# One attention and feed-forward block on eight cores: the value matmuls of key tiles 3 and 2 are issued two steps later, beside those of key tile 1

### What is the reference?

```python
x = x + layernorm(attn(layernorm(x)))
x = x + layernorm(ffn(layernorm(x)))

def attn(x):                       # x: 512 tokens x 128, H = 16 heads, HD = 8
    q, k, v = heads(x @ qkv_w.T + qkv_b)
    q, k = rope(q), rope(k)
    scores = einsum('bhid,bhjd->bhij', q, k) * HD ** -0.5
    attn = softmax(where(causal, -inf, scores))
    return einsum('bhij,bhjd->bhid', attn, v) @ proj_w.T + proj_b

def ffn(x):                        # hidden width 512
    h = silu(lin(x, w1, s1)) * lin(x, w2, s2)
    h = gelu(lin(h, h1, sh1))
    h = gelu(lin(h, h2, sh2))
    return lin(h, w3, s3)
```

### Which lines change?

The first two entries of `PV_LAGS` go from 23 to 25. For unit `u` the value matmuls of key tiles 3 and 2 are then issued in step 11`u` + 25 in place of step 11`u` + 23, directly ahead of those of tile 1. Matmuls, operands, banks and waits are the same; the order of TensorE's instructions is what differs. For unit 6 the two steps are 89 and 91, one on each side of the branch.

```diff
 EXP_LAG = 15
 M_LAG = 13
-PV_LAGS = (23, 3), (23, 2), (25, 1), (29, 0)
+PV_LAGS = (25, 3), (25, 2), (25, 1), (29, 0)
 ROWS_LAG, TURN_LAG, NORM_LAG = 30, 31, 31
```

### Where does the old version spend its time?

One profiled execution on the slowest core, in us unless ns is written; L12 is line 12 of the kernel. 1 busy time (PEld: TensorE's weight loads), 2 busy tenths in 40 slices (PEclk: granted clock), 3 DMA queues, 4 the chain that ended last, 5 costly groups with the idle time before them and its releaser, 6 DMA issues.

```text
span 180.3 us, 2860 instructions; the slowest of 8 cores (177.6 to 180.3 us)
## 1 busy us (share of the span) xinstructions
PE 153.4 (85%) x902; PEld 106.6 (59%) x902; DVE 128.8 (71%) x471; ACT 115.5 (64%) x227; POOL 74.8 (42%) x110
## 2 busy tenths in 40 slices
PE   3828969968998999999899887299999998999960
PEld 3714846457864577666666454165558876778850
DVE  3593779894978979797975979205966963937874
ACT  4209568956489787778677657056646469883830
POOL 8455950866762141414115681241655255020202
PEclk9985987985599999999999999659999999999998
DMA  4997000211011020202011000000000000000012
GB/s 123 213 307 246 0 2 0 62 33 29 0 32 26 5 58 4 58 0 58 0 33 33 0 4 0 7 0 0 0 0 4 0 0 0 0 2 4 27 31 58
DMA packets 4944, 6.57 MB, mean 36 GB/s; under 512 B 832, under 2 KB 3520, under 8 KB 4928
## 3 DMA queue, kind: packets, MB, share of 16 engines
q1 hardware_dynamic: 4496, 5.91, 12.0%
q10 hardware_dynamic: 432, 0.46, 0.9%
HBM read 4.01 MB, written 0.52 MB: 25 GB/s over the span
## 4 chain that ended last, share of the span: by engine, by line
PE 53%; ACT 15%; DVE 14%; issue 9%; POOL 5%; DMA 3%; POOLq 1%; DVEq 0%; ACTq 0%
PE banks L576 10%; PE banks L592 9%; PE banks L611 9%; PE banks L643 7%; PE banks L644 6%; PE banks L496 4%; DVE banks L1116 3%; PE banks L518 3%; DMA x_sb<-x 3%; DVE xn L1045 2%; PE banks L498 2%; PE banks L490 2%; POOL rstd L377 2%; DVE work L1173 2%; ACT work L845 2%
## 5 line engine op out<-in xcount | busy, mean ns | idle before, releaser
L1116 DVE CUSTOM_DVE_ANT_0 banks<-banks,later 128x128 f32<-128x128 f32 (+3 forms) x128 | 59.6, 517 | 11.4 <-PE banks L576 11.3
L813 ACT ACTIVATE probs<-banks 128x512 f32<-128x512 f32 (+1 forms) x88 | 46.3, 561 | 16.9 <-PE banks L592 16.8
L576 PE MATMUL banks<-alone_all,qT_all 128*128 128x512 f32 (+1 forms) x88 | 40.4, 469 | 3.5 <-DVE rowmax L1116 1.7
L592 PE MATMUL banks<-qT_exp,alone_all 128*128 128x128 f32 (+3 forms) x128 | 37.3, 355 | 4.6 <-issue 4.4
L444 POOL TENSOR_SCALAR_AFFINE_SELECT probs<-probs 128x512 f32<-128x512 f32 x32 | 20.3, 638 | 49.6 <-ACT probs L813 49.6
L576 PEld LDWEIGHTS banks<-alone_all,qT_all 128*128 128x128 f32 x88 | 17.9, 206 | 20.4 <-DVE rowmax L1116 12.5
L592 PEld LDWEIGHTS banks<-qT_exp,alone_all 128*128 128x128 f32 x128 | 25.0, 214 | 8.3 <-issue 6.1
L611 PE MATMUL banks<-probs,v_sb 128*32 128x128 f32 (+3 forms) x256 | 22.9, 453 | 0.9 <-POOL probs L444 0.5
L377 POOL TENSOR_TENSOR rstd<-veps,neg_half 128x4 f32<-128x4 f32 x8 | 8.5, 1061 | 26.9 <-DVE veps L1038 26.9
L1116 DVE DVE_READ_ACCUMULATOR2_ANT rowmax<- 128x1 f32 x128 | 18.0, 141 | 0.0
L644 PE MATMUL banks<-alone_all,w_hi 128*128 128x512 f32 (+1 forms) x48 | 16.4, 357 | 0.0
(11 more groups left out here) (127 smaller groups left out, 267.8 us busy)
## 6 DMA issues: line engine op xcount, KB each, us to landing
ffn_f<-ffn_w SPq DMA_DIRECT2D x4, 704.0 KB, 12.6
alone_all<-kT_flat SPq DMA_DIRECT2D x28, 64.0 KB, 2.0
x_sb<-x SPq DMA_DIRECT2D x2, 256.0 KB, 6.4
out<-x_sb SPq DMA_DIRECT2D x4, 128.0 KB, 1.9
wqkv<-qkv_w ACTq DMA_DIRECT2D x1, 192.0 KB, 4.3
qkvb<-qkv_b ACTq DMA_DIRECT2D x1, 192.0 KB, 6.7
ropes<-rope ACTq DMA_DIRECT2D x1, 64.0 KB, 10.2
wproj<-proj_w SPq DMA_DIRECT2D x1, 64.0 KB, 11.1
```

The lines of the kernel that those rows point to most:

```text
L576: nc.tensor.matmul(banks[:, BANK_S + n % SRING, 0:len(heads) * nk], qT_max[:, u % 2, qt * P:nk], kT[:, u % KRING, heads[0]:heads[-1] + 1, ...
L592: last = nc.tensor.matmul(banks[:, BANK_E + n % ERING, i * nq:(i + 1) * nq], kT[:, u % KRING, head, kt * P:(kt + 1) * P], qT_exp[:, u % 2, ...
L813: nc.scalar.activation(probs[:, kt, heads[0]:heads[-1] + 1, 0:nq], banks[:, BANK_E + n % ERING, 0:len(heads) * nq].rearrange("p (h n) -> p ...
L1116: last = nc.vector.tensor_tensor_reduce(score, score, later[:, (TILES - 1 - qt) * P:], 1.0, MASKED, ALU.add, ALU.max, rowmax[:, b, qt, hea ...
```

### What were the times without the change?

| what | value |
|---|---|
| median of 3 runs | 181.88 us |
| the profiled execution, its own time | 182.01 us |
| span of its slowest core | 180.3 us (cores 177.6 to 180.3) |
| mean granted TensorE clock | 0.910 to 0.936 |
| TensorE (PE) busy | 153.4 us, 85% |
| VectorE (DVE) busy | 128.8 us, 71% |
| ScalarE (ACT) busy | 115.5 us, 64% |
| GpSimd (POOL) busy | 74.8 us, 42% |
| chain that ended last | PE 53%, ACT 15%, DVE 14%, issue 9%, POOL 5%, DMA 3% |
| value matmuls L611 | x256, 22.9 us |

### Faster or slower?

Change in run time: +1.3%.

The change made the kernel slower: 184.17 us (median of 4 runs, 183.87 to 184.56) against 181.86 us (181.54 to 182.2), a ratio of 1.0128 with a 95% interval of 1.0099 to 1.0157, so about 2.3 us.

The account below looks back on a forecast made before the run. The prediction took TensorE as nearly all of the chain between 60 and 97 us, with step 3 held by VectorE's reduction. Its terms, -0.5 + 0.5 - 0.1 - 0.35 + 0.5, came to about 0: 181.9 us, range 181.0 to 182.8.

Parts of the forecast that it names:

- unit 0, ScalarE's chain starts earlier: Unit 0: the transposes move ahead of the value group, and ScalarE's chain, starting at 51.09, may start 0.5 us earlier.
- unit 2, behind a normalisation of the attention: Loop: step 3 waits on VectorE until about 71.3, the joint group ends at 73.3, not 72.8: 0.5 us lost.
- unit 3: Next unit of the loop: VectorE moves on at 79.99, TensorE's step 3 stands at 80.87; 0.1 us gained.
- unit 4, beside the first projection: After the first projection, where other waits hold TensorE: about 0.35 us gained.
- unit 5, hidden by layer-norm work: Unit 5: layer-norm work on VectorE and GpSimd hides the move; no term in the sum.
- unit 6, behind the branch: From 116.08 TensorE is the chain: the group adds 0.63 us, less 0.1 from an earlier branch; +0.5 in the sum.
- Joining saves TensorE 0.36 us a unit: Value groups of tiles 3, 2 and 1: joining saves 0.16 + 0.20 us a unit, 2.9 in all if TensorE alone counted.
- Step 3 waits for VectorE: Step 3's scores wait for VectorE's reduction of step 0's bank; 0.99 us out ahead brings a wait, 0.63 returns behind.
- The gains in the other units: Loop units other than the one losing 0.5 us: 0.1 gained in the next, about 0.35 after the first projection.
- the way to slower: Behind the branch scores take 0.80 us, so the group may cost 1.3; unit 0 gaining nothing, 183.0 us; slower 0.30.

### Why was the prediction wrong?

**The outcome.** The forecast was 181.9 us, no change, with 181.0 to 182.8 as the range; the kernel took 184.17, against 181.86 before. The main cause is that the value matmuls of tiles 3 and 2 moved from ahead of a wait to behind it. The fourth score matmul of a unit (step 3) cannot start until VectorE has reduced the bank of step 0, 1.47 us after VectorE's write of the maxima. What was taken out ahead of it won 0 to 0.47 us a unit, what was put behind it cost 0.65, and the five stretches of the attention loop between those writes grew from 50.59 to 52.06 us. With the move made in units 0 to 5 alone the kernel was 1.0080 times that of before; made in units 6 and 7 alone, where unit 6's group crosses TensorE's branch, it was 1.0070 times; together 1.0128, which is their sum within the intervals.

The terms of the forecast beside what was measured, in us (for units 1 to 5 the growth of the stretch that holds their value groups, for unit 6 that of the time behind the last write):

| term | forecast | measured |
|---|---|---|
| unit 0, ScalarE's chain starts earlier | -0.5 | about -0.1 |
| unit 1 | no term | +0.34 |
| unit 2, behind a normalisation of the attention | +0.5 | +0.65 |
| unit 3 | -0.1 | +0.18 |
| unit 4, beside the first projection | -0.35 | +0.21 |
| unit 5, hidden by layer-norm work | 0 | +0.11 |
| unit 6, behind the branch | +0.5 | +1.1 |

**Joining saves TensorE 0.36 us a unit: the size was nearly right, the use of it almost nil.** The joint group took 1.43 us where two groups had taken 0.79 and 0.78, and one slow score matmul (0.43 for 0.23) went, 0.34 us in all. The Trainium skill, page "TensorEngine Tiling (Array Packing)", section "Key Properties", says that a change of tiling mode drains TensorE; the trace agrees in so far as the first score matmul behind a value group of 32 columns took 0.2 us more. With all three tiles joined ahead of the wait (step 23) the five stretches fell by 0.17 us only: the value group of tile 1 had covered ScalarE's copy of the query transposes, and the exponential scores then started 0.05 us behind that copy in every unit.

**Step 3 waits for VectorE: right.** The prediction gave a loss of 0.5 us for the unit behind a normalisation of the attention; it was 0.65. Step 3 starts 1.47 us after VectorE's write of the maxima in that unit before the change, after it, and with 0.3 us more taken out ahead of it: all that is taken out becomes waiting. TensorE's waits on these reductions rose from 1.2 to 2.2 and then to 4.6 us.

**The gains in the other units: this step failed.** The prediction put unit 1 at nothing without a reason and reckoned with gains of 0.1 us in unit 3 and 0.35 us in unit 4; they lost 0.34, 0.18 and 0.21.

- In units 1 and 3 the limit was VectorE's again, and the prediction had the right rule but too much room above it. Step 3 could come earlier by only 0.35 and 0.52 us (from 1.82 and 1.99 us after the write to 1.47), less than the 0.65 put behind it. For unit 3 the prediction had 0.78 us: it set step 3's time in the chain view, 80.87, against VectorE's in the timeline, where step 3 stands at 80.71, and it took 0.1 us for the handover, which measured 0.2.
- In unit 4 the limit was another, which the prediction had left out: the one bank through which the key transposes of a unit and then the query transposes pass. The query transposes must wait until ScalarE has copied the key transposes out, 0.61 us in the trace; before, the group of tiles 3 and 2, 0.79 us, stood between the two and covered the copy. With the query transposes a step later that wait was gone, step 3 of this unit started 0.76 us earlier, and the stretch fell from 12.41 to 11.92 us although 0.29 us of transposes now stood behind the wait. In unit 3 the copy cost 0.05 us, in the others nothing.

**The gain of 0.5 us in unit 0: this step failed too.** ScalarE's chain did start earlier: on the cores with a granted clock of 0.50 from 42 to 48 us, the slowest among them, 2.5 to 2.6 us after the write of unit 1's maxima where it was 3.1 to 3.3 before. But on these cores the stretch from that write to that of unit 2's maxima went from between 12.0 and 12.3 us to between 11.9 and 12.0, a gain of 0.1 us or so. On the cores with a granted clock of 1.00 from 36 us on it became longer, from 11.06 us (one core) to 11.70 (two). What took the rest of the gain was not looked into.

**Behind the branch: the mechanism was right, the size was not.** Unit 6's group crossed the branch onto the chain. The prediction took 0.63 us for it, less 0.1; the dearer price, 1.3 us, stood only as the way to slower. TensorE runs at a granted clock of 0.50 there, and the group took 2.49 to 2.72 us over the cores where tile 1 alone had taken 1.44, so 1.05 to 1.28 us more. From VectorE's last write of the maxima to the end the time grew by 1.1 us as a median over the cores (67.08 to 68.19), and with the three tiles joined ahead of the branch it fell to 65.85.

### What carries over to other kernels?

Before work is moved on an engine from ahead of a wait to behind it, read how far the waiting instruction stands above the earliest time that its releaser allows (here 1.47 us after VectorE's write). Only that slack can be won, and what is put behind the wait is paid in full. An engine that shows no idle time may have no slack at all: the work ahead of the wait is then a filler, and the wait appears only when the filler leaves. Take all times of such a sum from one view. Look for every buffer that is used twice on either side of the filler (here one bank, beside a ring of three), since the next wait can lie right behind the first. And work that crosses a point where TensorE has stood still is to be priced at the clock granted behind it.

### What did the runs show of the hardware?

At the branch TensorE stood still for 3.25 to 4.45 us on all cores of all traces. Behind it the granted clock was 0.50, not equally long on all cores: in the kernel before until 3.6 to 6.5 us after the first matmul there. The Trainium skill, page "Runtime: NRT & Kernel Launch", section "Instruction fetch mechanics", says that a branch to instructions not yet fetched stalls the engine until they are brought in; the traces have the 3.25 to 4.45 us of standing still, and no run here shows what it was spent on.
